# Queries and keys projected for two pairs of tiles at once, in every second iteration

**Trace summary.** One profiled execution on the slowest core, in us unless ns is written; L12 is line 12 of the kernel. 1 busy time (PEld: TensorE's weight loads), 2 busy tenths in 40 slices (PEclk: granted clock), 3 DMA queues, 4 the chain that ended last, 5 costly groups with the idle time before them and its releaser, 6 DMA issues.

```text
span 559.2 us, 13353 instructions
## 1 busy us (share of the span) xinstructions
PE 535.7 (96%) x4367; PEld 515.3 (92%) x4368; DVE 374.5 (67%) x1115; ACT 244.5 (44%) x555; POOL 181.4 (32%) x211
## 2 busy tenths in 40 slices
PE   9999999999999999999999999599999999999991
PEld 9989989999999999999999888499999999999991
DVE  3896788678888878778797975365455554555440
ACT  1453355646556554555455563123333333333330
POOL 6332100141414325141423426632333333333332
PEclk9999999999999999999999999989999999999997
DMA  8882047010101011250107412522233322333321
GB/s 323 199 281 78 1 88 150 8 33 12 33 7 34 15 25 33 79 191 8 32 12 244 173 27 52 97 39 42 41 45 45 47 43 42 42 43 44 44 31 15
DMA packets 26511, 39.18 MB, mean 70 GB/s; under 512 B 7740, under 2 KB 23130, under 8 KB 25690
## 3 DMA queue, kind: packets, MB, share of 16 engines
q1 hardware_dynamic: 14206, 25.72, 15.9%
q0 software_dynamic: 11968, 8.09, 10.8%
q10 hardware_dynamic: 288, 4.72, 2.3%
HBM read 27.55 MB, written 10.88 MB: 69 GB/s over the span
## 4 chain that ended last, share of the span: by engine, by line
PE 74%; DVE 13%; issue 4%; POOL 3%; ACT 2%; DMA 2%; SPq 1%; POOLq 0%; DVEq 0%
PE bank L1368 14%; PE bank L1195 9%; PE bank L1171 7%; PE bank L1289 5%; PE bank L1353 4%; PE bank L1211 4%; PE bank L1274 3%; PE bank L1230 3%; PE bank L1262 3%; PE bank L1343 3%; PE bank L1345 3%; PE bank L1344 3%; PE bank L1346 3%; PE bank L1347 3%; DVE rinv L839 2%
## 5 line engine op out<-in xcount | busy, mean ns | idle before, releaser
L498 POOL DMA_INDIRECT out<-yout,idx x44 | 68.1, 1547 | 128.9 <-ACT yout L640 99.4
L1368 PE MATMUL bank<-w2s,hidt 128*128 x528 | 94.6, 330 | 1.3 <-ACT hidt L635 0.8
L1368 PEld LDWEIGHTS bank<-w2s,hidt 128*128 128x128 f32 x528 | 88.5, 192 | 2.1 <-issue 1.8
L450 POOL DMA_INDIRECT queue<-xr,sli x44 | 63.1, 1434 | 65.7 <-issue 63.4
L1195 PE MATMUL bank<-xpar,wpq 128*128 128x222 f32 (+1 forms) x660 | 83.0, 279 | 0.4 <-issue 0.2
L1195 PEld LDWEIGHTS bank<-xpar,wpq 128*128 128x128 f32 (+1 forms) x660 | 76.7, 192 | 1.9 <-ACT qk L579 0.5
L1015 DVE TENSOR_TENSOR ysum<-bank,b2s 128x192 f32<-128x192 f32 x44 | 15.7, 358 | 80.2 <-PE bank L1368 80.0
L630 ACT ACTIVATE hid<-bank 128x384 f32<-128x384 f32 x88 | 38.4, 488 | 70.0 <-PE bank L1347 70.0
L579 ACT COPY qk<-bank 128x444 f32<-128x444 f32 x66 | 34.9, 529 | 49.4 <-PE bank L1195 49.1
L640 ACT ACTIVATE yout<-ysum,xq 128x192 f32<-128x192 f32 x44 | 20.1, 456 | 78.3 <-DVE ysum L1015 78.3
L1289 PE MATMUL bank<-wo,zt 128*111 128x192 f32 x264 | 46.6, 327 | 0.8 <-ACT zt L599 0.8
(11 more groups left out here) (203 smaller groups left out, 1037.6 us busy)
## 6 DMA issues: line engine op xcount, KB each, us to landing
wb<-in_xt SPq DMA_DIRECT2D x11, 666.0 KB, 7.5
xq<-queue SPq DMA_DIRECT2D x44, 97.0 KB, 1.9
w1bs<-in_w SPq DMA_DIRECT2D x2, 1536.0 KB, 15.0
w1as<-in_w SPq DMA_DIRECT2D x1, 3072.0 KB, 10.7
w2s<-in_w ACTq DMA_DIRECT2D x1, 2880.0 KB, 12.0
out<-h SPq DMA_DIRECT2D x21, 83.2 KB
w2s<-in_w ACTq DMA_DIRECT2D x1, 1728.0 KB, 6.5
wb<-in_w_qkv SPq DMA_DIRECT2D x1, 1152.0 KB, 10.1
```

What stands on the lines that cost most here:

```text
L450: nc.gpsimd.indirect_dma_start(out=queue[:, :], out_offset=bass.IndirectOffsetOnAxis(sli[p][0:rows, c:c + 1], 0), in_=xr[p][0:rows, j, k, ...
L498: nc.gpsimd.indirect_dma_start(out=acc[:, :], out_offset=bass.IndirectOffsetOnAxis(idx[u][:, :], 0), in_=yout[u][:, :], in_offset=None, bo ...
L1368: last = mm(bank[y_bank(t)][:, 0:D], hidt[:, k, :], w2_f[:, bass.ds(e * (KH * D) + k * D, D)], start=(k == 0), stop=(k == KH - 1))
```

**Starting point.**

| what | us |
|---|---|
| median of three runs | 559.33 |
| the profiled execution, its own time | 560.96 |
| its span | 559.2 |
| TensorE busy (PE) | 535.7 (96%) |
| weight loads busy (PEld, beside PE) | 515.3 (92%) |
| VectorE busy (DVE) | 374.5 (67%) |
| ScalarE busy (ACT) | 244.5 (44%) |
| GpSimd busy (POOL) | 181.4 (32%) |
| projections of queries and keys, line 1195, 660 matmuls, busy | 83.0 |
| one iteration of the loop over pairs, from 213.70 to 238.60: PE busy | 24.90 of 24.90 |
| the same stretch: DVE, ACT, POOL busy | 19.69, 12.92, 7.89 |

**Reference program.**

```python
h = patches(x) @ W.T + b                      # 36 tokens an image, and the class token ahead of them
n = layernorm(h)
q = einsum('bsd,hde->bshe', n, W_Q) + b_Q     # k and v alike
scores = einsum('bqhe,bkhe->bhqk', q, k) / 8  # causal mask, softmax
h = h + einsum('bqhe,hed->bqd', pattern @ v, W_O) + b_O
n = layernorm(h)
p, idx = top_k(softmax(n @ gate_w + gate_b), 2)
out = h + sum over the two experts of p * (gelu(n @ w1[e] + b1[e]) @ w2[e] + b2[e])
```

**Patch.** Pairs 2 and 3, 4 and 5, 6 and 7, 8 and 9 are projected together, in iterations 1, 3, 5 and 7; iterations 2, 4, 6 and 8 project no queries and keys. Pairs 1 and 10 are projected as before. One matmul then has 444 columns, queries fill one bank and keys the other, and ScalarE empties each bank with two copies of 222 columns. The odd pairs' queries and keys lie where b2 and the end of w1's lower part lie later. So b2 is loaded after the scores of tile 19, and the high and low parts of experts 6 and 7 of that part of w1 are made in iteration 9 in place of iterations 4 and 5.

```diff
--- before.py
+++ after.py
@@ -103,7 +103,13 @@
         with nc.sbuf_tensor("wb", [P, 2 * EF], fp32) as wb:
             pass
+        ELATE = 6
+        with (nc.sbuf_tensor("w1bs_front", [P, EF + ELATE * F], fp32) as w1bs_front,
+              nc.sbuf_tensor("qkb1", [P, 3, 2, W2T], fp32) as qkb1):
+            pass
         w1bs = sb("w1bs", [P, 2 * EF])
+        assert 6 * W2T <= (E - ELATE) * F and 6 * W2T <= E * D
         NX = 4
...
@@ -147,6 +153,9 @@
         def wp(part, r0, r1, c0, c1):
             return wpq[r0:r1, part, c0:c1] if c1 <= 2 * HD else wpv[r0:r1, part, c0 - 2 * HD:c1 - 2 * HD]
+        with nc.sbuf_tensor("qkb0", [P, 3, 2, W2T], fp32) as qkb0:
+            pass
         b2s = sb("b2s", [P, E, D])
         xq = [sb(f"xq{u}", [P, ROW]) for u in range(U)]
...
@@ -296,6 +306,27 @@
             FIRSTQ, FIRSTS = 14, 20
+            STEP0 = {0: 0, 1: HC}
+            for n in range(2, LASTP, 2):
+                STEP0[n] = (n - 1) * HC + HC
+            STEP0[LASTP] = (LASTP - 1) * HC + HC
+            assert LASTP % 2 == 0
+            def two_pairs(i):
+                return 2 <= i < LASTP
+            def steps_made(i):
+                return STEP0[i - i % 2] + 2 * HC if two_pairs(i) else STEP0[i] + HC
+            def qk_of(i, c):
+                if i % 2 and i >= 3:
+                    return (qkb0, qkb1)[c // 3][:, c % 3, :, :]
+                return qk[:, c, :, :]
             def emb_bank(t):
@@ -348,8 +379,6 @@
                 sp.dma_start(gw0[:, :], gate_w[0:P, :]).then_inc(ld_small, 16)
                 sp.dma_start(gw1[0:D1, :], gate_w[P:D, :]).then_inc(ld_small, 16)
                 sp.dma_start(gw1[D1:D1 + 1, :], gate_b.rearrange("(a e) -> a e", a=1)).then_inc(ld_small, 16)
-                sp.dma_start(b2s[:, :, :].rearrange("p e d -> p (e d)"),
-                             b2.rearrange("(a e) d -> a (e d)", a=1).partition_broadcast(P)).then_inc(ld_small, 16)
                 sp.dma_start(b1r[:, :], b1.rearrange("e f -> (e f)").rearrange("(p n) -> p n", p=P)).then_inc(ld_b1, 16)
                 sp.wait_ge(pads, 1)
                 sp.dma_start(acc[NTOK:NTOK + P, :], padrow[:, 0:D]).then_inc(w_acc0, 16)
@@ -370,6 +399,10 @@
                         sp.wait_ge(v_full, 28)
                         sp.dma_start(w1a[:, :, :], w1[0:P, :, :]).then_inc(ld_w1a, 16)
+                sp.wait_ge(scored, 2 * LASTP)
+                sp.dma_start(b2s[:, :, :].rearrange("p e d -> p (e d)"),
+                             b2.rearrange("(a e) d -> a (e d)", a=1).partition_broadcast(P)).then_inc(ld_b2, 16)
                 sp.wait_ge(b1_w, 32)
                 sp.wait_ge(hib_done, E)
                 sp.dma_start(w1b[D1:D1 + 2, :, :].rearrange("a e f -> a (e f)"), b1_split[:, :]).then_inc(b1_in, 16)
@@ -575,8 +608,14 @@
                     last.then_inc(xt_out, 1)
                 def qk_evac(i, c):
-                    act.wait_ge(qk_full, i * HC + c + 1)
-                    nc.scalar.copy(qk[:, c, :, :].rearrange("p a t -> p (a t)"), bank[c % 2][:, 0:2 * W2T]).then_inc(qk_out, 1)
+                    if not two_pairs(i):
+                        act.wait_ge(qk_full, STEP0[i] + c + 1)
+                        nc.scalar.copy(qk_of(i, c).rearrange("p a t -> p (a t)"), bank[c % 2][:, 0:2 * W2T]).then_inc(qk_out, 1)
+                        return
+                    for n in range(2):
+                        act.wait_ge(qk_full, STEP0[i] + 2 * c + n + 1)
+                        nc.scalar.copy(qk_of(i, c)[:, n, :], bank[n][:, 0:W2T])
+                        nc.scalar.copy(qk_of(i + 1, c)[:, n, :], bank[n][:, W2T:2 * W2T]).then_inc(qk_out, 1)
                 def v_evac(t):
                     for b in range(2):
@@ -614,6 +653,8 @@
                 def high_b(e):
                     act.wait_ge(ld_w1b, 32)
+                    if e >= ELATE:
+                        act.wait_ge(scored, 2 * LASTP)
                     nc.scalar.copy(w1bh[:, e * F:(e + 1) * F], w1b[:, e, :]).then_inc(hib_done, 1)
                 def high_a(e, tiles, residuals=0):
@@ -659,16 +700,19 @@
                 act.sem_inc(y_scaled, 2)
                 for i in range(LASTP):
                     t0, t1 = 2 * i, 2 * i + 1
-                    if i >= 1:
+                    makes = i % 2 or i == LASTP - 1
+                    if makes:
                         qk_evac(i + 1, 0)
                     pt_evac(t0, 0)
                     pt_evac(t0, 1)
+                    if makes:
+                        qk_evac(i + 1, 1)
                     if i >= 1:
-                        qk_evac(i + 1, 1)
                         exp(t1)
                     pt_evac(t0, 2)
-                    for c in range(2 if i >= 1 else 3, HC):
-                        qk_evac(i + 1, c)
+                    if i == 0 or makes:
+                        for c in range(2 if i >= 1 else 3, HC):
+                            qk_evac(i + 1, c)
                     if i == 0:
                         exp(t1)
                     if i >= 1:
@@ -680,7 +724,7 @@
                     zt_evac(t0, 1)
                     if i >= 1:
                         row_copies(i - 1)
-                    if 1 <= i <= 4:
+                    if 1 <= i <= 3:
                         high_b(2 * i - 2)
                         high_b(2 * i - 1)
                     v_evac(t1)
@@ -699,6 +743,8 @@
                         high_a(7, 16, 14)
                         high_a(1, 18)
                     if i == 9:
+                        high_b(6)
+                        high_b(7)
                         high_a(2, 20)
                 v_evac(NT - 1)
                 act.dma_start(w2s[:, W2E:E, :, :], w2[:, W2E:E, :, :]).then_inc(ld_w2, 16)
@@ -1070,7 +1116,7 @@
                         norm_probs(t1, lambda: o_norm(t0 - 1))
                     else:
                         norm_probs(t1)
-                    if 2 <= i <= 5:
+                    if 2 <= i <= 4:
                         low_b(2 * i - 4)
                     if i >= 1:
                         route(i - 1)
@@ -1089,11 +1135,13 @@
                         early_counts()
                     if i == EARLYP + 1:
                         early_tables()
-                    if 2 <= i <= 5:
+                    if 2 <= i <= 4:
                         low_b(2 * i - 3)
                     if i == 8:
                         low_a(2)
                     if i == 9:
+                        low_b(6)
+                        low_b(7)
                         low_a(5)
                 low_a(6)
@@ -1101,6 +1149,7 @@
                 dve.wait_ge(scored, NT)
                 dve.wait_ge(tables, 1)
+                dve.wait_ge(ld_b2, 16)
                 for v in range(2):
                     nc.vector.memset(xh1[v][D1:D1 + 2, :].bitcast(fp32), 1.0)
                 dve.sem_inc(y_added, 1)
@@ -1183,18 +1232,29 @@
                 STEPS = ((WHI, XHI, P), (WLO, XHI, P), (WHI, XLO, P), (WHH, XHL, P), (WL1, XH1, D1 + 2))
                 def qk_proj(i, c):
-                    if c >= 2:
-                        pe.wait_ge(qk_out, i * HC + c - 1)
-                    elif i >= 1:
-                        pe.wait_ge(v_out, 4 * (i - 1) + c + 1)
-                    b = c % 2
                     for n in range(2):
+                        b, width = (n, 2 * W2T) if two_pairs(i) else (c % 2, W2T)
+                        if two_pairs(i):
+                            if c >= 1:
+                                pe.wait_ge(qk_out, STEP0[i] + 2 * (c - 1) + n + 1)
+                            else:
+                                pe.wait_ge(v_out, 4 * (i - 1) + n + 1)
+                        elif n == 0:
+                            if c >= 2:
+                                pe.wait_ge(qk_out, STEP0[i] + c - 1)
+                            elif i >= 1:
+                                pe.wait_ge(v_out, 4 * (i - 1) + c + 1)
                         cols = slice(n * HD + c * P, n * HD + (c + 1) * P)
                         for m, (w, x, rows) in enumerate(STEPS):
-                            last = mm(bank[b][:, n * W2T:(n + 1) * W2T], wpq[0:rows, w, cols], xp[0:rows, i, x, :],
-                                      start=(m == 0), stop=(m == len(STEPS) - 1))
-                    last.then_inc(qk_full, 1)
+                            if two_pairs(i):
+                                o, toks = bank[b][:, 0:width].rearrange("p (i t) -> p i t", i=2), xp[0:rows, i:i + 2, x, :]
+                            else:
+                                o, toks = bank[b][:, n * W2T:(n + 1) * W2T], xp[0:rows, i, x, :]
+                            last = mm(o, wpq[0:rows, w, cols], toks, start=(m == 0), stop=(m == len(STEPS) - 1))
+                        if two_pairs(i) or n == 1:
+                            last.then_inc(qk_full, 1)
                 def v_proj(t):
                     i, j = divmod(t, 2)
@@ -1202,10 +1262,10 @@
                         if t == 0:
                             pe.wait_ge(qk_out, HC - 1 + b)
```

(24 more changed lines are left out.)

**Predicted.** The prediction took TensorE, busy 96% of the attention stage's span, as the bound. Each two iterations lose 5.2 - 0.5 = 4.7 us, four times 18.8; 559.3 + 18.8 + 1 for later loads = 579 us, range 567 to 588.

**Outcome.** Slower: a run takes 7.6% more time than it did.

| | median us | ratio to the kernel before | 95% interval |
|---|---|---|---|
| before | 559.56 | | |
| changed | 602.29 | 1.0756 | 1.0711 to 1.0801 |

The change makes the kernel 42.7 us slower. The prediction said 579 us, 567 to 588.

The account below looks back on a forecast made before the run.

Parts of the forecast that it names:

- Direction, slower: Whole kernel: slower by over 0.5%, chance 0.87; within 0.5% 0.05, faster by over 0.5% 0.08.
- The pause: Iterations 2, 4, 6, 8, before the transposes of normalised rows: TensorE without projections has a hole of about 6.8 us.
- an iteration with both pairs: Odd iterations, where TensorE stays the bound: each grows by 12.4 - 7.2 = 5.2 us.
- The iteration ends at most some 0.5 us earlier: Iterations 2, 4, 6, 8: without their projections each saves at most some 0.5 us, as the transposes still wait.
- The price of a wide matmul: Projections in the attention stage: one matmul of 444 columns costs about 0.206 us, a straight line from narrower ones.
- the gain from it: Projections: sixty wide matmuls, 12.4 us, replace 120 narrow ones, 14.4 us; 8 us less in the four places.
- GpSimd's four sends as what ends the pause: Even iterations: GpSimd's value for the normalised rows comes behind four indirect sends, a chain that does not wait for projections.
- The way by which the change would have won: Attention loop: sends start earlier as TensorE runs ahead, the hole closes, only 8 us of narrower work count: 551 us.
- The later loads of b2 and w1: Iteration 9, nearer the expert stage: first loads of its rows queue behind them; up to 4 us loss, 1 taken.

**Why the prediction was wrong.**

The main cause of the measured 42.7 us: projecting two pairs in every second iteration takes from the other iterations the work that TensorE did while VectorE made its next operands. The four iterations with both pairs' projections grow by 5.5 us each (22.0 us in all). The four emptied ones do not save the time of the work that they lost but hold a pause of 6.4 to 6.8 us, and behind each pause TensorE runs for some 10 us at half its clock (17.4 us in all by the trace). The load of b2 and the work on experts 6 and 7 of w1, moved to the end of the attention stage, bring 4.4 us behind the last scores, and 1.6 us are gained in other places. With the pause filled by matmuls that nothing uses the kernel took 586.43 us in place of 602.29, which is the clock's share shown by itself.

- **Direction, slower: right**, and for the reason given, filler moved away from where it hid a wait. The pause was forecast at 6.8 us and is 6.4 to 6.8; an iteration with both pairs was forecast to grow by 5.2 us and grew by 5.2 to 5.6 (22.0 us together, where 20.8 were forecast).
- **"The iteration ends at most some 0.5 us earlier": the step that failed.** Up to the end of the pause this was so: the transposes behind it came 0.0 to 0.5 us earlier than before, counted from the scores that open the iteration. But the sum took TensorE's work behind the pause at the speed that it had before, so a lower clock stood in it at nothing. Its granted clock is 0.54 for the 10.7 us behind the pause in iteration 4, the same 24 products take 2.49 us in place of 1.37, and the emptied iterations take 3.3 to 5.1 us longer than before, 16.6 us together, where the forecast had counted 2 us of gain. These 18.6 us are most of the 22 us between the forecast loss of 19.8 us and the 42.1 us between the two spans. With the wide matmuls split back to 222 columns the slow stretches stayed (and 608.43 us were measured), so the pause brings them and not the width.
- **The trace of before showed it.** Behind its expert tile at 355.91 us TensorE paused for 5.21 us, and the same kind of work then took 0.52 us where it had taken 0.34. TensorE's timeline of the kernel before:

```profile
352.87 0.34 PE L1346 MATMUL bank<-w1bs,xhl 128*128 x1
...
361.94 0.48 PE L1326 MATMUL bank<-ident,xq 128*128 128x128 f32 x1 [5.21 <-DMA xq<-queue]
...
363.86 0.52 PE L1346 MATMUL bank<-w1bs,xhl 128*128 x1
...
369.86 0.27 PE L1326 MATMUL bank<-ident,xq 128*128 128x128 f32 x1
...
374.46 0.27 PE L1326 MATMUL bank<-ident,xq 128*128 128x128 f32 x1
```

and its windows behind the pause:

```profile
361.94:366.50 4.56, 4.44 (x14) 3.99 (x15) 2.78 (x17) 0.16 (x1) 1.36 (x1) 0.50 0.52 92
```

  A granted clock of 0.50 is the level of 1.2 GHz. The rows have a price too: the same work on a tile took 369.86 - 361.94 = 7.92 us behind the pause and 374.46 - 369.86 = 4.60 us the next time, 3.3 us less. Four times that, an estimate of 13 us, would have put the forecast at 592 us; the four pauses cost 17.4. The Trainium skill, page "TensorE: Matmul & The Clock Gate", section "What's actually happening", says that the clock of an idle TensorE is halved and that activity releases it; the traces here agree: 0.54 behind 6.4 us of pause, and 1.00 where the pause was filled.
- **The price of a wide matmul: right, the gain from it too large.** 0.206 us were forecast and 0.205 measured. But a narrow one costs 0.113 us in a long row of them, not the 0.12 taken, so the gain is about 5 us and not 8: with the width alone taken back the kernel took 6.1 us more. The Trainium skill, page "TensorE: Matmul & The Clock Gate", section "Back-to-back issue gap", says that in a row of weight loads and matmuls both set the spacing; here both spacings were measured with a weight load for each matmul, and twice the columns took 1.8 times as long, not twice, which fits that but does not show the two parts by themselves.
- **GpSimd's four sends as what ends the pause: only its last part.** With the reciprocal root put ahead of the sends the pauses were still 4.6 to 6.1 us long and the kernel took 598.00 us. VectorE's maximum, subtraction, residual sum, row sum and reciprocal fill the rest. The forecast of the pause was not hurt, since both chains end within 1.2 us of each other and neither waits for the projections. The way by which the change would have won, sends that start earlier and close the pause, did not come: the first send began 3.7 to 3.9 us behind the scores that open the iteration, as before.
- **The later loads of b2 and w1: mis-sized.** 1 us was taken, up to 4 allowed. With these moves alone the kernel was 5.7 us slower than before; its trace puts 3.5 us of that behind the last scores, where the changed kernel has 4.4, and most of the rest in one wait of TensorE that is not explained. The loads of the first routed rows stand in SyncE's queue behind a load that waits for ScalarE's copies of experts 6 and 7; that opens a pause of 6.8 us, and again a slow stretch. With the first routed rows loaded ahead of that load the kernel took 597.36 us, 4.9 us less than the changed one, and from the last scores to the end 245.1 us, no longer than the 246.0 us of the kernel before.

What stays open: whether wide projections spread over both iterations would win anything was not tried, and neither was a cure for the queue's order together with one for the pauses.

**What to carry to other kernels.**

Work of the busiest engine may also be the cover of another engine's chain. Before moving it, read in the trace when the next operand comes without it: if that time stays, a saving there is idle time, and the place that takes the work in pays in full. For TensorE the pauses of 4.6 to 6.9 us here cost more than their length, as the clock was lower behind them; look in the trace of the kernel before for a pause of that kind and take the price from the rows behind it. When a buffer is shared with a later stage, follow the queue in which its load now stands, since every load behind it in order waits too.

**What the runs showed of the hardware that was not expected.**

- After a pause of 6.4 us TensorE, working without a break, had a granted clock of 0.54 for 10.7 us; after one of 6.87 us, 0.57 for the next 5.1 us.
- Behind a pause of 4.55 us (with GpSimd's root ahead of the sends) the first transpose still ran in 0.32 us, but the 24 products 0.5 us later took 2.49 us and the mask 4.6 us later 0.99. The granted clock was 1.00 in the pause, 0.77 in the first 0.85 us behind it and 0.50 after that: it fell when TensorE was already at work again.
- With 220 matmuls more, whose results nothing uses, the kernel took 15.9 us less than the changed one.
